# Rows stage of a graph layer: first pair's conv1 on unsplit fp32 operands, with setup loads, scaling and splits in another order

**Trace summary.** How to read it: one execution, slowest core, us unless ns; L and a number is a source line. 1 busy time by engine, 2 the same in 40 slices (tenths; PEclk the granted TensorE clock), 3 DMA queues, 4 the chain that set the end, 5 groups by cost and what they waited for, 6 DMA issues and landing times.

```text
span 277.7 us, 4249 instructions; the slowest of 8 cores (275.0 to 277.7 us)
## 1 busy us (share of the span) xinstructions
PE 262.0 (94%) x1520; PEld 228.2 (82%) x1520; DVE 202.2 (73%) x440; ACT 148.1 (53%) x266; POOL 87.3 (31%) x95
## 2 busy tenths in 40 slices
PE   8698999999999999997989999999999999999972
PEld 8487999997888788875868888888887888898971
DVE  0885777843538675964864979686999859998884
ACT  2465888875347664625755542748242754233463
POOL 2236666802658354010000027100084100290420
PEclk9999999999999999999999999999999999999998
DMA  5884445003878553283310040220400300003202
GB/s 112 235 208 97 129 138 142 32 0 87 233 236 214 173 138 128 88 210 120 117 39 0 0 151 2 76 77 2 143 8 0 115 1 0 4 1 113 77 1 76
DMA packets 18697, 25.84 MB, mean 93 GB/s; under 512 B 2036, under 2 KB 11892, under 8 KB 18676
## 3 DMA queue, kind: packets, MB, share of 16 engines
q1 hardware_dynamic: 18532, 25.44, 32.1%
q10 hardware_dynamic: 144, 0.13, 0.1%
HBM read 19.27 MB, written 6.29 MB: 92 GB/s over the span
## 4 chain that ended last, share of the span: by engine, by line
PE 65%; DVE 15%; DMA 7%; ACT 5%; issue 4%; SPq 2%; POOL 1%; DVEq 0%; ACTq 0%; POOLq 0%
PE gl_gate L1549 22%; PE gl_gate L1587 10%; PE gl_work L1549 10%; PE gl_work L482 5%; PE gl_work L1587 4%; DMA tr_x<-xT 3%; PE gl_work L496 3%; DMA gl_spectra_in<-products_f 3%; PE gl_gate L482 2%; PE gl_gate L463 2%; PE gl_work L1631 1%; PE gl_work L463 1%; DVE gl_u L1390 1%; DVE gl_x L1493 1%; PE gl_work L1644 1%
## 5 line engine op out<-in xcount | busy, mean ns | idle before, releaser
L922 POOL TENSOR_TENSOR gl_rstd<-gl_moments,gl_eps 128x4 f32<-128x4 f32 x3 | 1.7, 556 | 84.3 <-DVE gl_moments L1402 84.3
L753 POOL TENSOR_TENSOR hf_low<-spectra,hf_high 128x512 fp32r<-128x512 f32 x14 | 19.3, 1383 | 24.6 <-ACT hf_high L943 24.6
L323 POOL TENSOR_TENSOR tr_taps_low<-tr_taps,tr_taps_high 128x512 fp32r<-128x512 f32 (+1 forms) x11 | 17.0, 1553 | 13.8 <-DVE tr_taps_high L423 13.8
L379 DVE TENSOR_TENSOR taps_spectrum_low<-gl_work,taps_spectrum_high 128x448 fp32r<-128x448 f32 x24 | 14.8, 622 | 5.7 <-ACT taps_spectrum_high L343 5.6
L1549 PE MATMUL gl_gate<-x_high,w_hh_high 128*128 128x512 f32 (+1 forms) x46 | 17.9, 389 | 0.0
L1549 PE MATMUL gl_gate<-gl_nmp_high,w_ih_high 128*128 128x512 f32 (+1 forms) x46 | 17.8, 386 | 0.0
L943 ACT ACTIVATE hf_high<-spectra 128x512 fp32r<-128x512 f32 x14 | 8.8, 631 | 16.5 <-PE gl_gate L1587 16.5
L1549 PE MATMUL gl_gate<-x_low,w_hh_high 128*128 128x512 f32 (+1 forms) x46 | 17.6, 382 | 0.0
L1549 PE MATMUL gl_gate<-x_high,w_hh_low 128*128 128x512 f32 (+1 forms) x46 | 17.5, 381 | 0.0
L1549 PE MATMUL gl_gate<-gl_nmp_high,w_ih_low 128*128 128x512 f32 (+1 forms) x46 | 17.5, 380 | 0.0
L1549 PE MATMUL gl_gate<-gl_xc_high,w_ih_low 128*128 128x512 f32 (+1 forms) x46 | 17.5, 380 | 0.0
(11 more groups left out here) (338 smaller groups left out, 888.9 us busy)
## 6 DMA issues: line engine op xcount, KB each, us to landing
products_f<-yf_out SPq DMA_DIRECT2D x16, 256.0 KB, 2.8
gl_spectra_in<-products_f SPq DMA_DIRECT2D x6, 512.0 KB, 3.7
tr_taps<-taps SPq DMA_DIRECT2D x7, 384.0 KB, 4.5
tr_taps<-taps SPq DMA_DIRECT2D x8, 256.0 KB, 4.2
tr_x<-xT SPq DMA_DIRECT2D x8, 256.0 KB, 4.4
x<-xT SPq DMA_DIRECT2D x4, 512.0 KB, 4.5
w_ih_raw<-w_ihT SPq DMA_DIRECT2D x4, 384.0 KB, 4.6
out<-gl_res SPq DMA_DIRECT2D x3, 512.0 KB, 2.9
```

The costliest lines, as they stand in the source:

```text
L323: pool.tensor_tensor(taps_low_in[q % 2][:, cut], taps_in[q % 2][:, cut], taps_high_in[:, cut].bitcast(F32), ALU.subtract).then_inc(s_il, 1)
L379: dve.tensor_tensor(weights_of(1, g), transformed(g), weights_of(0, g).bitcast(F32), ALU.subtract).then_inc(s_tl, 1)
L753: engine.tensor_tensor(hf[f % 2][1], spectra[:, :, 2 * f:2 * f + 2, :], hf[f % 2][0].bitcast(F32), ALU.subtract).then_inc(done, 1)
```

**Old kernel.**

- median of three runs: 279.51 us
- the profiled execution: 279.55 us
- its span on the slowest core (core 3): 277.7 us
- spans of the eight cores: 275.0 to 277.7 us
- granted TensorE clock, cores: 0.988 to 1.000
- TensorE (PE) busy: 262.0 us, 94%
- VectorE (DVE) busy: 202.2 us, 73%
- ScalarE (ACT) busy: 148.1 us, 53%
- GpSimd (POOL) busy: 87.3 us, 31%
- chain that ended last: PE 65%, DVE 15%, DMA 7%, ACT 5%, issue 4%

**Reference program.**

```python
# x: (128, 128, 256) fp32, adj: (128, 128, 128) fp32
xc = jnp.transpose(x, (0, 2, 1))
h = _bn(_conv1d(xc, conv1_w, 0), bn1_g, bn1_b, bn1_m, bn1_v)   # 256 -> 256, one tap
h = jax.nn.relu(h)
h = _bn(_conv1d(h, conv2_w, 8), bn2_g, bn2_b, bn2_m, bn2_v)    # 256 -> 256, 17 taps
x_conv = jnp.transpose(jax.nn.relu(h + xc), (0, 2, 1))
s = x @ w_se.T + b_se
...
# A = exp(-distances of s) * mask, messages, a GRU over [x_conv, A @ msg], then
x = _layernorm(x + gru_out)
support = jnp.einsum('bni,io->bno', x, weight)
x = _layernorm(x + jnp.einsum('bnm,bmo->bno', adj, support) + bias)
```

**Modification.** For the first pair of batches conv1 takes `x` and the scaled weights as they are, in fp32 (two products, each of which TensorE carries out as two matmul records, in place of six on fp32r parts); their split is made later, for the pairs from the second on, and `x` of the first pair is not split. The raw weights lie over the high part of `x` of pair 0, which is free then, and no longer over the low weights; waits for that are added. ScalarE's queue issues the loads of batch norm, identity, `w_se` and its bias, and SyncE no longer does, so that the weights, the rest of the first taps and `x` move forward in its order. The diagonals of the scale are made and multiplied ahead of those of the shift, in two matmuls of 256 columns for four of 128, into two banks. VectorE scales the weights and makes the shift rows before it makes most of the low parts of the taps. The high parts of the third pair's taps are made between the low parts of the second pair's, and ScalarE takes `x` of the third pair between the taps of the second.

```diff
 SE_ROWS = 2 * 32 + SE
+SCALED = 5
+SHIFT_ROWS = 9
 CONV1_SPLIT = 11
...
-    w_at = upper.free[0][0]
     w = [sb(f"conv1_{part}", [P, KT, W_OUT], F32R) for part in ("low", "high")][::-1]
-    w_raw = over("conv1_raw", w_at, [P, KT, W_OUT], F32)
     x = [sb(f"x_{i}", [P, KT, 2 * P]) for i in range(2)]
+    x_at = upper.free[0][0]
     xp = [[sb(f"x_{part}_{i}", [P, KT, 2 * P], F32R) for part in ("high", "low")] for i in range(2)]
+    w_raw = over("conv1_raw", x_at, [P, KT, W_OUT], F32)
     se_raw = sb("se_bias", [P, SE_COLS])
...
     c_banks, f_banks, t_banks = banks
-    b_bank = c_banks[2]
+    scale_rows, shift_rows = c_banks[2][:, 0:D], f_banks[0][:, 0:D]
...
-            if q >= 2:
-                sp.wait_ge(s_xl, q - 1)
+            if q == 2:
+                sp.wait_ge(s_c, 2)
+            elif q > 2:
+                sp.wait_ge(s_xl, q - 2)
             cols = slice((q % 2) * 2 * P, (q % 2 + 1) * 2 * P)
...
         sp.dma_start(taps_in[0][:, 0:OFIRST], taps[:, 0:OFIRST]).then_inc(s_taps_first, 16)
-        sp.dma_start(bn[:, 0:4], bn1).then_inc(s_bn_in, 16)
-        sp.dma_start(ident[:], identity).then_inc(s_ident, 16)
         sp.dma_start(w_raw[:, :, 0:D], conv1_wT).then_inc(s_w_in, 16)
-        sp.wait_ge(s_pool, 5)
-        sp.dma_start(w_raw[:, :, D:D + SE], w_seT.rearrange("(k p) m -> p k m", p=P)[:, :, 0:SE]).then_inc(s_w_in, 16)
-        for row in (0, 32):
-            sp.dma_start(se_raw[row:row + 1, 0:SE], se_bias[0:SE].rearrange("s o -> o s")).then_inc(s_se_in, 16)
         sp.dma_start(taps_in[0][:, OFIRST:], taps[:, OFIRST:OSTEP]).then_inc(s_taps[0][0], 16)
...
-        for q in range(PAIRS):
-
-            pool.wait_ge(s_xh, q + 1)
+        for q in range(1, PAIRS):
+
+            pool.wait_ge(s_xh, q)
             pool.tensor_tensor(xp[q % 2][1][:], x[q % 2][:], xp[q % 2][0][:].bitcast(F32), ALU.subtract).then_inc(s_xl, 1)
...
             act.wait_ge(s_x[q % 2], 16 * (q // 2 + 1))
-            if q >= 2:
+            if q == 2:
+                act.wait_ge(s_w, CONV1_SPLIT)
+            elif q > 2:
                 act.wait_ge(s_c, 2 * (q - 1))
...
-        taps_high(groups(0)[:OFIRST])
-        x_high(0)
-        taps_high(groups(0)[OFIRST:])
+        act.dma_start(bn[:, 0:4], bn1).then_inc(s_bn_in, 16)
+        act.dma_start(ident[:], identity).then_inc(s_ident, 16)
+        act.wait_ge(s_pool, 5)
+        act.dma_start(w_raw[:, :, D:D + SE], w_seT.rearrange("(k p) m -> p k m", p=P)[:, :, 0:SE]).then_inc(s_w_in, 16)
+        for row in (0, 32):
+            act.dma_start(se_raw[row:row + 1, 0:SE], se_bias[0:SE].rearrange("s o -> o s")).then_inc(s_se_in, 16)
+        taps_high(groups(0))
+        h_high(0)
         x_high(1)
-        h_high(0)
+        taps_high(groups(1)[:OFIRST + 1])
+        x_high(2)
+        taps_high(groups(1)[OFIRST + 1:])
         for q in range(PAIRS):
-            if q + 2 < PAIRS:
+            if 0 < q < PAIRS - 2:
                 x_high(q + 2)
...
                 turns = tap_turns(q + 1)
-                if q == 0:
-                    taps_high(groups(1))
                 for b in range(2):
...
         dve.wait_ge(s_ident, 16)
-        dve.wait_ge(s_bn, 5)
         for n in range(2):
+            dve.wait_ge(s_bn, 3 + 2 * n)
             for k in range(KT):
...
                 dve.tensor_scalar(diag[:, at:at + P], ident[:], bn[:, n, k:k + 1], None, ALU.mult).then_inc(s_diag, 1)
-        taps_low(groups(0)[:OFIRST])
+        taps_low(groups(0)[:1])
+
+        dve.wait_ge(s_w_in, 32)
         dve.wait_ge(s_bc, 1)
-
-        dve.tensor_copy(bias[:, 0:D], b_bank[:, D:2 * D]).then_inc(s_w, 1)
+        for k in range(KT):
+            dve.tensor_tensor(w_raw[:, k, 0:D], w_raw[:, k, 0:D], scale_rows, ALU.mult).then_inc(s_w, 1)
+        taps_low(groups(0)[1:OFIRST])
+
+        dve.wait_ge(s_bc, 2)
         dve.wait_ge(s_se_in, 32)
+        dve.tensor_copy(bias[:, 0:D], shift_rows).then_inc(s_w, 1)
         dve.tensor_copy(bias[:, D:W_OUT], se_raw[:]).then_inc(s_w, 1)
-        dve.wait_ge(s_w, 5)
-        dve.tensor_tensor(bias[32:64, 0:D], b_bank[32:64, D:2 * D], bias[32:64, 0:D].bitcast(F32), ALU.subtract).then_inc(s_w, 1)
+        dve.wait_ge(s_w, SCALED + 2)
+        dve.tensor_tensor(bias[32:64, 0:D], shift_rows[32:64, :], bias[32:64, 0:D].bitcast(F32), ALU.subtract).then_inc(s_w, 1)
         dve.tensor_tensor(bias[32:64, D:W_OUT], se_raw[32:64, :], bias[32:64, D:W_OUT].bitcast(F32), ALU.subtract).then_inc(s_w, 1)
-        dve.wait_ge(s_w_in, 32)
-        for k in range(KT):
-            dve.tensor_tensor(w_raw[:, k, 0:D], w_raw[:, k, 0:D], b_bank[:, 0:D], ALU.mult).then_inc(s_w, 1)
-        dve.wait_ge(s_w, 7 + KT)
-        chain = rounded_parts(dve, (s_w, 7 + KT), w[0][:], w[1][:], w_raw[:])
+        taps_low(groups(0)[OFIRST:])
+        chain = rounded_parts(dve, (s_w, SHIFT_ROWS), w[0][:], w[1][:], w_raw[:])
         assert chain[1] == CONV1_SPLIT
...
-        taps_low(groups(0)[OFIRST:])
         h_low(0)
-        taps_low(groups(1))
+        taps_low(groups(1)[:-1])
+        taps_in_high(2, 0)
+        taps_low(groups(1)[-1:])
+        taps_in_high(2, 1)
         h_low(1)
-        for n in range(len(OCHUNKS)):
-            taps_in_high(2, n)
         for q in range(2, PAIRS):
...
             i = q % 2
-            pe.wait_ge(s_xl, q + 1)
+            if q == 0:
+                pe.wait_ge(s_x[0], 16)
+                pe.wait_ge(s_w, SCALED)
+            else:
+                pe.wait_ge(s_xl, q)
+                pe.wait_ge(s_w, CONV1_SPLIT)
+            terms = [(xp[i][0], w[0]), (xp[i][0], w[1]), (xp[i][1], w[0])] if q else [(x[0], w_raw)]
             for b in batches:
...
                 to = c_banks[(2 * q + b) % 3][:, 0:W_OUT]
-                n = 0
-                for l, r in ((0, 0), (0, 1), (1, 0)):
+                for n, (l, r) in enumerate(terms):
                     for k in range(KT):
-                        nc.tensor.matmul(to, xp[i][l][:, k, b * P:(b + 1) * P], w[r][:, k, :], start=n == 0, stop=False)
-                        n += 1
+                        nc.tensor.matmul(to, l[:, k, b * P:(b + 1) * P], r[:, k, :], start=n == k == 0, stop=False)
+                if q == 0:
+                    pe.wait_ge(s_w, SHIFT_ROWS)
                 nc.tensor.matmul(to, ones[:], bias[:], start=False, stop=True).then_inc(s_c, 1)
...
         for _ in range(WARM_UP):
-            nc.tensor.matmul(b_bank[:, 0:P], all_ones[:], all_ones[:], start=True, stop=True)
+            nc.tensor.matmul(scale_rows[:, 0:P], all_ones[:], all_ones[:], start=True, stop=True)
         pe.wait_ge(s_tdft, 16)
...
-        pe.wait_ge(s_diag, 2 * KT)
-        for n in range(2 * KT):
-            mm = nc.tensor.matmul(b_bank[:, n * P:(n + 1) * P], all_ones[:], diag[:, n * P:(n + 1) * P], start=True, stop=True)
-        mm.then_inc(s_bc, 1)
+        for n, to in enumerate((scale_rows, shift_rows)):
+            pe.wait_ge(s_diag, KT * (n + 1))
+            nc.tensor.matmul(to, all_ones[:], diag[:, n * D:(n + 1) * D], start=True, stop=True).then_inc(s_bc, 1)
         pe.wait_ge(s_taps[0][0], 16)
         taps_of(0, groups(0)[OFIRST:])
-        pe.wait_ge(s_w, CONV1_SPLIT)
         conv1(0)
...
             if q + 1 == PAIRS:

```

**Estimate beforehand.** TensorE was taken to set the pace behind the first 25 us; 3.95 us of opening waits less 0.32 and 0.9 gives 2.7, so 279.5 - 2.7 = 276.8 us, 8 in 10 between 275.7 and 278.4 us.

**Effect.** Run time went down by 0.74%.

| | before | after |
|---|---|---|
| median of eight runs | 279.91 us (279.49 to 280.5) | 277.65 us (277.03 to 278.98) |
| ratio to before | | 0.9926, 95% interval 0.9904 to 0.9949 |
| the profiled execution | 279.55 us | 277.46 us |
| spans of the eight cores | 275.0 to 277.7 us | 272.5 to 275.6 us |
| DVE busy | 202.2 us | 203.7 us |

The changed kernel is 2.26 us faster, 0.7%. The forecast was 276.8 us, with a range of 275.7 to 278.4 us.

The account below looks back on a forecast made before the run.

Parts of the forecast that it names:

- the opening: First 25 us of the rows stage: time TensorE no longer waits there should arrive at the end nearly whole.
- The wait for the third pair's low parts: TensorE's 1.30 us idle for low parts of the third pair's taps, attacked by VectorE rounding them during the second's.
- The waits for the diagonals: TensorE's opening idle of 1.15 us, attacked by scale's diagonals ahead of shift's and batch norm loaded first on another queue.
- for taps to land: TensorE's opening idle of 0.49 us for taps, attacked by moving their load up by four small issues.
- 1.01 us wait for the weights: TensorE's opening idle for the conv1 weights' low part, attacked by first-pair conv1 needing only the scaled weights.
- 0.9 us of waits left standing: Opening waits kept: taps still must land, and VectorE owes three splits before lowering the first pair's rows.
- The sum: Total expected saving of 2.7 us: 3.95 us of opening waits less 0.32 and 0.9 us.
- 0.32 us for the unsplit conv1: Added cost in the first pair: 0.88 us per batch of 260 columns against 0.72 split, 0.16 more, twice.
- The way to no gain: ScalarE's table load delays diagonals; VectorE's queue stalls TensorE in the second pair: about 279.8 us; within 0.5% given 0.13.

**Why the prediction was right in the total and wrong in its parts.**

**The main cause.** The gain of 2.26 us comes from two parts of the change: the earlier landing of the rest of the first taps, because four small loads no longer stand before it in SyncE's queue, and the rounding of the third pair's taps ahead of the last low part of the second pair. Both bring forward TensorE's first product with split taps, that of the third pair, behind which nothing is different in kind. The kernel before with these two alone took 277.04 us (ratio 0.9901, 0.9877 to 0.9926), the whole change 277.65 us (0.9926, 0.9904 to 0.9949). With the loads put back the change took 278.92 us, with the rounding put back 279.21 us, and the rounding alone in the kernel before gave 278.26 us. By TensorE's start of the first split taps, medians of eight cores, the rounding is worth 25.32 - 23.94 = 1.38 us and the loads on top of it 23.94 - 22.98 = 0.96 us; together 2.34 us, where the whole change moves it by 2.30 us. The four loads are the batch norm's constants, the identity, `w_se` and its bias; the bias is issued twice, so five issues left the queue, where the forecast said four. With them the diagonals' product came earlier too, and how much of the 0.96 us would be left without that no run shows.

**That the opening matters and reaches the end: right.** The forecast said that TensorE sets the pace behind the first 25 us and that what it saves there arrives nearly whole. The start of the split taps moved by 2.30 us, the start of the next stage by 2.36 us and the time by 2.26 us. It is less exact in other kernels: with the rounding put back that start was 1.03 us earlier than before and the time 0.37 us less.

**The wait for the third pair's low parts, 1.30 us, would go: right.** It is gone, and taking the rounding out of the change moves that start by 1.27 us, putting it alone into the kernel before by 1.38 us.

**The waits for the diagonals, 1.15 us, and for taps to land, 0.49 us: wrong in how they would pay.** The forecast counted both as gone, but for a share of 0.9 us. The row for the taps still shows 0.51 us. What changed is when the wait ends, 8.93 instead of 10.14 us. The wait for the diagonals stood in front of it, and its removal was counted as a gain of its own. Whoever takes away only the first of two waits in a row waits for the second instead. With the loads back on SyncE, but scale ahead of shift, the wait for the taps was 1.73 us on core 2, about the 1.15 + 0.49 us of before. Only the earlier landing turned it into time.

**The unsplit conv1 would take away the 1.01 us wait for the weights: right in the row, wrong in the time.** This is the step that failed. TensorE started conv1 2.5 us earlier (11.29 for 13.80) and gained nothing by it, for it then waited 1.76 us for VectorE in the second pair. The kernel that had the loads and the rounding alone, and kept the split conv1, reached the split taps at the same time as the change. Taking the unsplit conv1 out of the change did cost 1.94 us at that place (279.27 us), but on two cores only 0.5 to 0.6 us; on the others TensorE's granted clock fell to 0.5 of full speed behind the longer wait (cores 0, 1, 2 and 5), or VectorE waited for the third pair's taps to land (cores 3, 5 and 7). So the parts lean on each other. My reading is that the split of the weights, deferred behind the first taps, loses what the unsplit conv1 wins; no run has the unsplit conv1 with the early split, so this isn't shown.

**0.9 us of waits left standing: too small.** They were 0.51 + 1.76 = 2.27 us. VectorE's three splits were named in the forecast; that one of them would take 1.47 us instead of 0.42 us was not. It met GpSimd's subtraction, and with GpSimd held back until the splits were done the kernel took 276.68 us and TensorE waited 0.72 us. In the kernel before, the same thing hit the weights' low part on core 3: it took 1.64 us there, begun 0.39 us behind GpSimd's operation of 1.48 us, and 0.70 us in the change. On the other cores before it hit this one or another of VectorE's splits, which took 1.34 to 1.77 us. The change removed one collision by not splitting the first x, and opened another with the second.

**The sum, 2.7 us for 2.3: it nearly closed because two errors offset each other.** The forecast added four waits of TensorE (1.15, 0.49, 1.01 and 1.30, together 3.95 us) and took off 0.32 us for the dearer conv1 and 0.9 us of waits left. With 2.27 us in place of 0.9 this gives 3.95 - 0.32 - 2.27 = 1.36 us, where core 3 before and core 7 after differ by 25.41 - 23.03 = 2.38 us. The rest is how a wait was read. TensorE's idle time in the matmul rows begins at the modelled end of the last matmul, and is too short by the tail of that. The weight loads' idle times don't have that tail. These are the kernel before (core 3) and the change (core 7):

```profile
8.49 0.97 PEld L509 LDWEIGHTS gl_gate<-tr_diagonals,tr_all_ones 128*128 128x128 f32 x8 [1.50 <-DVE tr_diagonals L392]
...
10.14 0.68 PEld L482 LDWEIGHTS gl_work<-tr_tap_dft,tr_taps 128*128 128x128 f32 x4 [0.68 <-DMA tr_taps<-taps]
...
13.69 0.30 PEld L463 LDWEIGHTS gl_work<-tr_conv_high,tr_x_high 128*128 128x128 f32 x2 [1.36 <-DVE tr_conv_low L74]
...
18.39 0.68 PEld L482 LDWEIGHTS gl_work<-tr_tap_dft,tr_taps 128*128 128x128 f32 x4 [0.69 <-DVE taps_spectrum_low L379]
...
25.38 0.19 PEld L482 LDWEIGHTS gl_work<-tr_tap_dft_high,tr_taps_high 128*128 128x128 f32 x1 [1.48 <-issue]
```

```profile
8.93 0.68 PEld L496 LDWEIGHTS gl_work<-tr_tap_dft,tr_taps 128*128 128x128 f32 x4 [0.91 <-DMA tr_taps<-taps]
...
17.49 0.68 PEld L496 LDWEIGHTS gl_work<-tr_tap_dft,tr_taps 128*128 128x128 f32 x4 [2.11 <-DVE taps_spectrum_low L384]
```

1.50 + 0.68 + 1.36 + 0.69 + 1.48 = 5.71 us before, 0.91 + 2.11 = 3.02 us after. The difference, less the 0.32 us that the unsplit conv1 costs, is 5.71 - 3.02 - 0.32 = 2.37 us, and the starts say 2.38. Two smaller terms are left out and nearly cancel: TensorE's first two groups of taps end 0.21 us later in the change, and its products with the diagonals take about 0.2 us less. The wait at 18.39, ahead of the second pair's fourth group, had been left out of the forecast's sum.

**0.32 us for the unsplit conv1: right.** A batch goes from 11.30 to 12.30 us in the change, 1.00 us with its bias row, where six split products and the bias row take 0.72 + 0.12 = 0.84 us. The bias row in the chain of the kernel before:

```profile
20.89 0.12 PE gl_gate L465
```

**The way to no gain: half of it happened.** It had two halves. The first, ScalarE's table load ahead of its DMA issues, didn't come: in the trace of the change the first issue on ScalarE is at 0.74 us and the table load at 3.07 us, behind all of them. The second did: VectorE, with splits and low parts queued up, stalled TensorE in the second pair for 1.76 us, more than the 1.15 us of the first wait. The gain survived it: with this stall the way from the landing to the split taps was still 14.1 us, where before it was 14.45 us or more, and the landing came 1.3 us earlier (medians of 10.18 and 8.91 us).

**What to carry to other kernels.**

Waits that stand one behind the other on an engine don't add up to a gain: find the one event that the whole chain hangs on (here a load's landing) and ask for each part of a change whether it moves that event or something behind it. Starting work earlier on the busiest engine gives nothing if its next wait is for an engine whose list begins with the same event. And price a wait by the starts of the operations behind it or by the weight loads' idle time, not by the matmul's idle time, which was 0.2 to 0.4 us too short for each wait here.

**What the runs showed of the hardware.**

VectorE subtractions with both inputs in SBUF stood still when they began behind a GpSimd operation that reads SBUF, whatever their own size. The smallest one, of 32 x 4 elements, shows it in the kernel before with the loads and the rounding alone. On core 1 it began 0.04 us behind GpSimd's operation and took 1.25 us, on core 6 it began 0.05 us ahead and took 0.14 us:

```profile
9.80 1.27 POOL L323 TENSOR_TENSOR tr_x_low<-tr_x,tr_x_high 128x512 fp32r<-128x512 f32 x1 [4.12 <-ACT tr_x_high L332]
9.84 1.25 DVE L401 TENSOR_TENSOR tr_bn_shift<-tr_se_bias,tr_bn_shift 32x4 fp32r<-32x4 f32 x1
...
9.99 0.14 DVE L401 TENSOR_TENSOR tr_bn_shift<-tr_se_bias,tr_bn_shift 32x4 fp32r<-32x4 f32 x1
10.04 1.27 POOL L323 TENSOR_TENSOR tr_x_low<-tr_x,tr_x_high 128x512 fp32r<-128x512 f32 x1 [4.43 <-ACT tr_x_high L332]
```

Where a longer VectorE operation began first, GpSimd was the one to wait: in the change with the loads put back, on core 1, VectorE's subtraction of 128x256 began at 18.37 us and kept its 0.43 us, and GpSimd's, begun at 18.52, took 1.40 us instead of 1.27.

VectorE's copies to fp32r from SBUF to SBUF, with one input, were held as well. In the change (core 7) one took 1.75 us beside GpSimd and 0.43 us alone:

```profile
20.30 1.84 POOL L321 TENSOR_TENSOR tr_taps_low<-tr_taps,tr_taps_high 128x768 fp32r<-128x768 f32 x1 [1.83 <-DVE tr_taps_high L431]
20.67 1.75 DVE L431 CAST tr_taps_high<-tr_taps 128x512 fp32r<-128x512 f32 x1
...
28.90 0.43 DVE L431 CAST tr_taps_high<-tr_taps 128x512 fp32r<-128x512 f32 x1 [0.17 <-PE gl_work L496]
```

Low parts that VectorE takes from PSUM (`taps_spectrum_low`) kept their 0.61 us beside GpSimd, as at 17.35 us in the change while GpSimd ran from 17.20 to 18.47. The Trainium skill, "SBUF — State Buffer", section "Who interferes with whom", says that VectorE with two SBUF inputs contends with a GpSimd instruction that reads SBUF, that with at most one it doesn't outside of some faster modes, and that the order of issue decides who blocks. The rows agree with all three: the subtractions, the low parts from PSUM, and the 32 x 4 elements on cores 1 and 6. The copies were held with a single SBUF input; in which mode they ran no row shows.

Moving the issue of a load by 2.4 us (4.75 to 2.35) moved its landing by only about 1.2 us (10.14 to 8.93 on the slowest cores): from issue to landing it took 5.4 us before and 6.5 us after.

TensorE's granted clock fell behind some of these waits. In the change with conv1 split again it went to 0.53 to 0.62 over 4 us (15 to 19 us) on cores 0, 1 and 2 behind waits of 3.17, 2.61 and 2.60 us, and to 0.50 in 15 to 17 us on core 5 behind 2.46 us, while cores 3, 4, 6 and 7 stayed at 1.00 behind 3.29, 2.46, 2.58 and 2.46 us. So the wait's length alone doesn't decide it, and what does isn't shown. A matmul pair of 260 columns took 0.64 us there and 0.40 us at full clock. In the profiled execution of the kernel before the clock fell this way on two cores (0 and 4), in that of the change on none; what that adds to the gain isn't shown, as the medians over the cores leave it out.
